# A four-layer transformer on one core: the maxima turned in a bank half of their own, the opening's loads reordered, one activation table for Exp and Ln

## The chip, the cores and the metric

One core of a Trainium2 chip runs the program. The metric is the device time of one execution in microseconds, the median of several runs.

## The reference, cut to what matters

The input is x, 4 batches of 256 tokens with 256 features, a side input `fside` of the same shape and a condition vector per batch. Each of four layers is: scale by a gain, attention, add; scale by a gain, feed-forward, add. The gains depend only on the side input and are what the kernel's class `Gains` computes:

```python
decay = exp(-exp(w)) * (0.5 + 0.5 * tf)
ek = exp(minimum(kf, 30.0)); ekv = ek * vf
nf, df = scan(a = a * decay + ekv_t, b = b * decay + ek_t)   # and nb, db backwards
euk = exp(minimum(u + kf, 30.0))
num = nf + nb - ekv + euk * vf
den = df + db - ek + euk
base = sigmoid(r) * (num / maximum(den, 1e-08))
out = base * (0.8 + 0.2 * tf)
```

Layer 0's attention has 16 heads of 16 features, is causal and works on quantized weights and tokens; layer 3's is the same without the mask and the quantization; layer 1's has 16 heads of 128 features with a window. Layers 1 and 2 have routed experts, whose stores need tensors in device memory that begin as zeros.

## The kernel before, in words

Every stage is a `Block`: each engine gets a list of instructions and all engines meet at its end, SyncE (SP) too. In the tables PE is TensorE, DVE is VectorE, ACT is ScalarE, POOL is GpSimd and PEld TensorE's weight load.

The opening. `load_constants` (L99) issues 14 loads from SP and waits for all. `weights_l0` issues three more. `Gains.prepare` (L134) loads `kT` (the side input, 1 MB), and ACT makes exp(exp(w)), tf (a Sigmoid) and `ek`, DVE `dec`, `rest` and `ekv`. In the same block SP issues 28 stores of zeros and two small ones (`Routed.clear`) and waits until all have landed (L152). Then `alone` (L295) runs two gain pieces in a block of its own.

A gain piece (a layer's half and 128 of the features) is 15 steps, spelled out in `Gains.vector` and `Gains.scalar`. DVE scans forward, ACT scales, DVE scans back and makes `num` and `den`. The quotient is exp(-ln(den)): ACT does Relu, Ln and Exp on `seed` (L276 to L282) in steps 0, 1 and 2 of the next piece, and DVE takes it from step 4 on (L231). Two pieces run alone in the opening, four beside layer 0's attention, eight beside layer 1's, two alone ahead of layer 2 (`gains4`). The attentions host them: after each of their own steps ACT and DVE run the next one or two gain steps, by a fixed share of steps (L722, L754, L1068, L1123).

Attention of layers 0 and 3, `attention_small_heads` (L494). It goes over 32 pairs of heads (8 steps to a batch). In step s TensorE scores pair s + 5 straight (for the maxima, banks 0 to 2) and pair s turned (for the probabilities, banks 3 to 5), and every second step weighs a group of four heads into the lower half of bank 6. DVE takes the maxima of the straight scores, ACT the exponentials of the turned ones. All else goes through bank 7, `spare`, as jobs in one fixed list with the step and the place in it (0 ahead of the scores, 1 behind them): the projections `k`, `q` and `v` of the next batch, `back` (a finished batch's results turned to tokens), and `rows`. A rows job turns a group's maxima (4 x 256) to rows, ACT copies them, and SP places them in `q` by a small DMA, for the turned scores to subtract. A job waits until the one before it has been read out of the bank (L572): `k` and `q` are read by DVE in layer 0 and by ACT in layer 3, `back` by DVE, `rows` by ACT.

Attention of layer 1, `attention_wide_heads` (L900), has 64 slots; in each TensorE scores an item, does projection jobs, turns the probabilities of the item before (L1004, which waits for ACT's L1060) and weighs.

ACT holds one table set at a time; the build puts an `ACT_TABLE_LOAD` ahead of a function that the set in place lacks. Ln's set as it is chosen lacks Exp, and Exp's lacks Ln, so each piece changes twice. The program has 54 such loads.

## Time and profile before

| | us |
|---|---|
| median of 3 runs | 1712.79 (1710.78, 1712.79, 1727.09) |
| the profiled execution | 1704.38 |
| its span, first to last instruction | 1703.1 |
| TensorE busy in the span | 1061.4 (62%) |
| VectorE busy | 981.6 (58%) |
| ScalarE busy | 619.4 (36%) |
| GpSimd busy | 350.0 (21%) |

The rows below come from that one profiled execution; L12 is line 12 of the kernel before. A time in brackets behind an instruction is the idle time of its engine ahead of it, with what ended it. The granted clock is a share of TensorE's 2.4 GHz.

### The profile page before, as it was taken

What the parts mean: (1) busy time and instruction counts of PE and PEld (TensorE: products, weight loads), DVE (VectorE), ACT (ScalarE), POOL (GpSimd) and SP (SyncE); (2) the same over time, 40 slices, a digit from 0 to 9 for tenths busy, and PEclk for the clock granted to TensorE, in tenths of its full rate; (3) what the DMA queues carried; (4) which work ended last, traced back from release to release, by engine and by line L of the source; (5) the groups of instructions that cost most, each with busy time, mean ns of one, the idle gap of its engine ahead of it and who ended that gap; (6) DMA issues with size and microseconds to landing.
All of it is one profiled execution on the core that took longest, in us unless ns stands there. A gap on an engine that the chain in (4) does not pass through costs nothing. (4 is left out here: it accounts for less than half of the span.)

```text
span 1703.1 us, 17508 instructions
## 1 busy us (share of the span) xinstructions
PE 1061.4 (62%) x5548; PEld 675.4 (40%) x5548; DVE 981.6 (58%) x1992; ACT 619.4 (36%) x1376; POOL 350.0 (21%) x288
## 2 busy tenths in 40 slices
PE   0027665388888888887486730515166785788865
PEld 0013433333455454554245530203055574555433
DVE  1654777425888898787373247574944432244256
ACT  1322557101566555657323414101022220144343
POOL 0000000002222222220006700340067771000022
PEclk9996889579999999999688975757579987799787
DMA  8300000300000100000237740006067775100000
GB/s 338 127 0 2 2 3 1 124 0 7 25 13 13 38 1 13 1 1 1 70 136 258 277 182 0 1 0 229 12 178 226 233 224 179 50 2 3 1 1 25
DMA packets 46493, 127.50 MB, mean 75 GB/s; under 512 B 8387, under 2 KB 14235, under 8 KB 44195
## 3 DMA queue, kind: packets, MB, share of 16 engines
q1 hardware_dynamic: 35651, 94.91, 16.2%
q0 software_dynamic: 10752, 31.47, 5.6%
q8 instruction: 46, 0.75, 0.2%
q14 instruction: 44, 0.36, 0.1%
HBM read 94.77 MB, written 31.85 MB: 74 GB/s over the span
## 5 line engine op out<-in xcount | busy, mean ns | idle before, releaser
L1253 POOL DMA_INDIRECT l_moe_got<-routed_rows,l_moe_get x96 | 99.4, 1036 | 248.3 <-DVE l_moe_get L1514 219.5
L1079 POOL TENSOR_TENSOR l_attn_k<-tok 128x512 f32<-128x512 f32 x32 | 51.6, 1613 | 368.5 <-DVE tok L1106 368.5
L1319 PE MATMUL l_moe_banks<-l_moe_xsT,l_moe_wt 128*88 128x128 f32 (+1 forms) x768 | 111.1, 293 | 0.0
L1528 DVE CAST l_moe_put<-l_moe_got 64x1 uint32<-64x1 f32 (+1 forms) x128 | 19.3, 151 | 155.9 <-ACT l_moe_half L1422 98.6
L1262 POOL DMA_INDIRECT routed_out<-l_moe_y,l_moe_put x96 | 95.8, 998 | 41.2 <-issue 23.2
L1319 PEld LDWEIGHTS l_moe_banks<-l_moe_xsT,l_moe_wt 128*88 128x88 f32 (+1 forms) x768 | 100.8, 184 | 0.5 <-issue 0.4
L1415 ACT ACTIVATE l_moe_xsT<-l_moe_banks 128x256 f32<-128x256 f32 x96 | 36.7, 383 | 176.5 <-PE l_moe_banks L1308 175.8
L1046 ACT ACTIVATE l_attn_probs<-l_attn_banks,l_attn_bias 128x128 f32<-128x128 f32 (+1 forms) x128 | 52.6, 417 | 116.7 <-DVE l_attn_bias L1117 116.6
L248 DVE TENSOR_TENSOR_SCAN gains_f<-gains_dec,gains_f 128x256 f32<-128x256 f32 x128 | 89.2, 756 | 0.3
L1106 DVE TENSOR_TENSOR tok<-l_attn_banks,l_attn_sin 64x512 f32<-64x512 f32 x128 | 88.1, 688 | 1.7
L1308 PE MATMUL l_moe_banks<-ident,l_moe_got 128*128 128x128 f32 x192 | 44.2, 315 | 68.2 <-DMA l_moe_got<-routed_rows,l_moe_get 67.8
L750 DVE TENSOR_REDUCE l_attn_top<-l_attn_banks 128x2 f32<-128x512 f32 x64 | 41.3, 687 | 75.9 <-PE l_attn_banks L634 75.5
L1079 POOL TENSOR_TENSOR l_attn_q<-tok 128x512 f32<-128x512 f32 x32 | 46.0, 1437 | 173.8 <-DVE tok L1106 173.8
L634 PE MATMUL l_attn_banks<-l_attn_k,l_attn_q 16*128 16x256 f32 (+1 forms) x512 | 76.0, 420 | 5.0 <-DVE l_attn_top L750 3.9
L1004 PE MATMUL l_attn_banks<-ident,l_attn_probs 128*128 128x128 f32 x192 | 37.2, 308 | 62.7 <-ACT l_attn_probs L1060 62.6
L288 ACT ACTIVATE gains_f<-gains_f,gains_rest 128x255 f32<-128x255 f32 x128 | 56.1, 503 | 46.0 <-DVE gains_f L222 46.0
L642 PE MATMUL l_attn_banks<-l_attn_q,l_attn_k 32*128 32x256 f32 (+1 forms) x512 | 72.0, 402 | 0.7 <-ACT l_attn_probsT L712 0.7
L984 PE MATMUL l_attn_banks<-hT,l1a_w_k 128*128 128x512 f32 x128 | 66.1, 644 | 6.1 <-PEq L315 6.1
L319 ACT ACT_TABLE_LOAD x8 | 10.3, 1283 | 161.2 <-PEq L1228 47.5
L222 DVE TENSOR_TENSOR_SCAN gains_f<-gains_dec,gains_ekv 128x256 f32<-128x256 f32 x64 | 50.1, 835 | 31.5 <-remote 30.8
L1328 PE MATMUL l_moe_banks<-l_moe_wt,l_moe_inner 128*64 128x256 f32 (+1 forms) x256 | 64.8, 416 | 1.2 <-DVE l_moe_inner L1532 1.2
L1004 PEld LDWEIGHTS l_attn_banks<-ident,l_attn_probs 128*128 128x128 f32 x192 | 24.0, 152 | 103.9 <-ACT l_attn_probs L1060 91.4
(334 smaller groups left out, 2703.5 us busy)
## 6 DMA issues: line engine op xcount, KB each, us to landing
l_moe_wt<-in_l_w_e SPq DMA_DIRECT2D x64, 304.0 KB, 3.6
l_moe_wt<-in_l_w_e SPq DMA_DIRECT2D x32, 512.0 KB, 5.2
routed_out<-gains_first_zeros SPq DMA_DIRECT2D x28, 512.0 KB, 14.1
l_moe_wt<-routed_out SPq DMA_DIRECT2D x8, 1024.0 KB, 4.8
l_moe_wt<-routed_out SPq DMA_DIRECT2D x8, 768.0 KB, 6.0
gains_kT<-in_fsideT SPq DMA_DIRECT2D x2, 1024.0 KB, 6.4
l1a_w_q<-in_l_w_q SPq DMA_DIRECT2D x4, 512.0 KB, 5.3
l1a_w_k<-in_l_w_k SPq DMA_DIRECT2D x4, 512.0 KB, 6.9
```

The source lines that it names most:

```text
L248: last = dve.tensor_tensor_scan(state, decay, state, 0.0, ALU.mult, ALU.add)
L288: last = act.activation(state, state, ACT.Copy, scale=self.rest[:, i, ct, b:b + 1])
L634: last = pe.matmul(straight[:, i % 3, cols], q[of, b % 2, g, nt * P:(nt + 1) * P], k[of, b % 2, g, 0:cols.stop - cols.start], start=not ca ...
L642: last = pe.matmul(turned[:, i % 3, cols], k[of, b % 2, g, nt * P:(nt + 1) * P], q[of, b % 2, g, queries], start=not causal, stop=not caus ...
L984: last = pe.matmul(into, w[:, g % 2, ct, n * P:(n + 1) * P], m.hT[:, ct, t], start=ct == 0, stop=ct == CT - 1)
L1004: last = pe.transpose(turned[:, n * P:(n + 1) * P], probs[:, i % 2, n * P:(n + 1) * P], m.ident[:, :])
L1079: pool.tensor_tensor(qk["qk".index(kind)][:, u % 2, h, :], straight[:, n % 2, :], crossed[:, n % 2, :], ALU.add).then_inc(s_pos, 1)
L1106: last = dve.tensor_tensor(pair(crossed[dst, r % 2, :]), pair(x[src, :]), sin[src, :].unsqueeze(1).broadcast_to([64, 2, T]), ALU.mult)
L1253: pool.indirect_dma_start(got[:, u % RING, :], None, routed.rows, bass.IndirectOffsetOnAxis(ap=get[:, u:u + 1], axis=0)).then_inc(gathered ...
L1262: pool.indirect_dma_start(routed.out, bass.IndirectOffsetOnAxis(ap=put[:, u:u + 1], axis=0), y[:, u % STORES, :], None).then_inc(scattered ...
L1319: last = pe.matmul(banks[0:rows_i, 2 + u % 2, n * P:(n + 1) * P], wt[:, u % ring, at:at + rows_i], xsT[:, u % 2, ct, :], start=ct == 0, st ...
L1328: last = pe.matmul(banks[of, 6 + u % 2, 0:C], of_inner[0:n_down, u % 2, of], wt[0:n_down, u % ring, w_in + e * C:w_in + (e + 1) * C], star ...
```

## The change

Four edits. (1) A class `Arrivals` replaces `load_constants`: one list of SP issues, in the first block of `prepare`, with `kT` and three small tiles first and under a semaphore of their own, then the other constants, layer 0's weights, and the zeros. The zeros are waited for after layer 0. TensorE, ACT and DVE wait for the first four. (2) The pieces that ran alone follow in `prepare`'s own block. (3) ACT loads the set that has Exp and Ln ahead of the pieces and of the two attentions that host some, and the seed's steps 0, 1, 2 become 0, 1, 3, the scalings' 1 to 4 become 2, 4, 5, 6. (4) In the small-head attention the maxima are turned into the upper half of bank 6 in steps of their own, outside the list of jobs; the transposes back of the first three batches move from steps 2 and 3 after a batch to 3 and 7.

```diff
+class Arrivals(Stage):
...
+        self.first = [(side, "fsideT"), (m.ones, "ones"), (m.wu, "wu"), (m.condT, "condT")]
+        self.rest = [(m.xT, "xT"), (m.ident, "ident"), (m.ident_b, "ident_b"), (m.mask_causal, "mask_causal"),
+                     (m.mask_window, "mask_window"), (m.mask_turned, "mask_turned"), (m.later, "later"), (m.slot, "slot"),
+                     (m.within, "within"), (m.first, "first"), (m.rank, "rank8")]
...
+    def issue(self, sp, weights):
+        for tile, name in self.first:
+            sp.dma_start(tile[:], self.d[name]).then_inc(self.early, 16)
+        for tile, name in self.rest:
+            sp.dma_start(tile[:], self.d[name]).then_inc(self.late, 16)
+        for (tile, source), loaded in zip(weights.pairs, weights.loaded):
+            sp.dma_start(tile, source).then_inc(loaded, 16)
+        sp.wait_ge(self.zeroed, 1)
+        n = self.m.routed_1.clear(sp, self.zeros, self.d["null_1"], self.filled)
+        n += self.m.routed_2.clear(sp, self.zeros, self.d["null_2"], self.filled)
+        self.n_filled = 16 * n
...
+    def arrive(self, weights):
...
             def _(sp):
...
+                sp.wait_ge(self.late, self.n_late)
+                for loaded in weights.loaded:
+                    sp.wait_ge(loaded, 16)
+
+    def clear(self):
+        with self.nc.Block() as block:
+            @block.sync
+            def _(sp):
+                sp.wait_ge(self.filled, self.n_filled)
...
@@ -131,37 +163,46 @@
...
+    def prepare(self, first, pieces, arrivals=None, weights=None):
...
+        self.done = self.counted = first
+        self.host(pieces)
...
+                def arrived(eng):
+                    if arrivals is not None:
+                        eng.wait_ge(arrivals.early, arrivals.n_early)
+                    else:
+                        eng.wait_ge(loaded, 16)
...
-                    sp.dma_start(kT[:], d["fsideT"]).then_inc(loaded, 16)
-                    if clear:
-                        sp.wait_ge(zeroed, 1)
-                        n = m.routed_1.clear(sp, zeros, d["null_1"], filled) + m.routed_2.clear(sp, zeros, d["null_2"], filled)
-                        sp.wait_ge(filled, 16 * n)
+                    if arrivals is not None:
+                        arrivals.issue(sp, weights)
+                    else:
+                        sp.dma_start(kT[:], d["fsideT"]).then_inc(loaded, 16)
...
                 @block.tensor
                 def _(pe):
+                    arrived(pe)
                     pe.matmul(total[:, :], m.ones[0:64, :], m.condT[:, :], start=True, stop=True).then_inc(tf_sum, 1)
...
+                    arrived(act)
                     act.activation(dw[:, :, :], m.wu[:, 0, :, :], ACT.Exp).then_inc(dw_ready, 1)
                     act.wait_ge(dw_ready, 1)
                     act.activation(dw2[:, :, :], dw[:, :, :], ACT.Exp, scale=-1.0).then_inc(w_ready, 1)
...
                     act.activation(tf[:, :], total[:, :], ACT.Sigmoid).then_inc(tf_ready, 1)
                     act.wait_ge(capped, 1)
                     act.activation(ek[:, :, :], ek[:, :, :], ACT.Exp).then_inc(ek_ready, 1)
+                    act.preload_act_table_set(EXP_AND_LN)
+                    for step in range(self.steps()):
+                        self.scalar(act, step)
 
                 @block.vector
                 def _(dve):
                     own = Tally(dve, own_dve)
                     dve.memset(eps[:, 0:1], -LEAST)
                     dve.memset(eps[:, 1:2], LEAST)
-                    dve.wait_ge(loaded, 16)
+                    arrived(dve)
                     dve.tensor_scalar(ek[:, :, :], kT[:, :, :], 30.0, None, ALU.min).then_inc(capped, 1)
                     dve.wait_ge(tf_ready, 1)
-                    dve.tensor_scalar(self.minus[:, :], tf[:, :], -0.2, -0.8, ALU.mult, ALU.add)
+                    own.link(dve.tensor_scalar(self.minus[:, :], tf[:, :], -0.2, -0.8, ALU.mult, ALU.add))
                     own.link(dve.tensor_scalar(dfac[:, :], tf[:, :], 0.5, 0.5, ALU.mult, ALU.add))
                     dve.wait_ge(w_ready, 1)
                     for b in range(B):
@@ -189,7 +233,8 @@
                                                       op0=ALU.add, op1=ALU.mult))
                     dve.wait_ge(ek_ready, 1)
                     own.link(dve.tensor_tensor(ekv[:, :, :], ek[:, :, :], kT[:, :, :], ALU.mult))
-        self.done = self.counted = first
+                    for step in range(self.steps()):
+                        self.vector(dve, step)
 
     def host(self, pieces):
...
@@ -267,7 +312,7 @@
         base = self.counted
         i, ct = p // 2, p % 2
         inside = n < self.last - self.first
-        if k < 3 and n:
+        if k in (0, 1, 3) and n:
             q = p - 1
             if k == 0:
                 act.wait_ge(self.s_den, q - base + 1)
@@ -280,9 +325,10 @@
             else:
                 act.wait_ge(self.s_log, q - base + 1)
                 act.activation(self.seed[:, :], self.seed[:, :], ACT.Exp, scale=-1.0).then_inc(self.s_seed, 1)
-        if 1 <= k < 5 and inside:
-            which, half = (k - 1) // 2, (k - 1) % 2
-            act.wait_ge(self.s_ahead, 4 * (p - base) + k)
+        if k in (2, 4, 5, 6) and inside:
+            at = (2, 4, 5, 6).index(k)
+            which, half = at // 2, at % 2
+            act.wait_ge(self.s_ahead, 4 * (p - base) + at + 1)
             for b in (2 * half, 2 * half + 1):
                 state = self.f[:, which, b * T:b * T + T - 1]
                 last = act.activation(state, state, ACT.Copy, scale=self.rest[:, i, ct, b:b + 1])
@@ -291,19 +337,6 @@
             if p > base:
                 act.wait_ge(self.s_gain, p - base)
             act.activation(self.z[:, :], self.kT[:, ct, :], ACT.Exp, bias=self.m.wu[:, 1, i, ct:ct + 1]).then_inc(self.s_euk, 1)
-
-    def alone(self):
-
-        with self.nc.Block() as block:
-            @block.vector
-            def _(dve):
-                for step in range(self.steps()):
-                    self.vector(dve, step)
-
-            @block.scalar
-            def _(act):
-                for step in range(self.steps()):
-                    self.scalar(act, step)
 
 
 def apply_condition(nc, m, name, i, tok=False):
...
@@ -523,12 +556,10 @@
             first = PAIRS * (b - 1)
...
-            jobs += [(first + 2 * PAIRS + 2 + nt, 1, "back", b, nt) for nt in range(2)]
-        jobs += [(2 * g - 3, 1, "rows", g // GROUPS, g % GROUPS) for g in range(groups)]
+            jobs += [(first + 2 * PAIRS + 2 + (nt if b == B - 1 else 1 + 4 * nt), 1, "back", b, nt) for nt in range(2)]
...
@@ -571,12 +602,7 @@
                         if n >= 1:
                             wait_read(pe, jobs[n - 1][2:])
                         bank = spare
-                        if what == "rows":
-                            g = GROUPS * b + i
-                            pe.wait_ge(s_top, HG * (g + 1))
-                            for nt in range(2):
-                                last = pe.transpose(bank[0:HG, nt * P:(nt + 1) * P], top[:, g % 2, nt, :], m.ident[:, :])
-                        elif what == "back":
+                        if what == "back":
...
+
+                def turn_maxima(g):
+
+                    pe.wait_ge(s_top, HG * (g + 1))
+                    if g >= 3:
+                        pe.wait_ge(s_kept, g - 2)
+                    if g:
+                        pe.wait_ge(s_maxima_read, g)
+                    for nt in range(2):
+                        last = pe.transpose(maxima[:, nt * P:(nt + 1) * P], top[:, g % 2, nt, :], m.ident[:, :])
+                    last.then_inc(s_maxima, 1)
...
                     pe.wait_ge(s_exp, HG * (g + 1))
                     if g:
                         pe.wait_ge(s_kept, g)
+                    pe.wait_ge(s_maxima_read, min(g + 3, groups))
...
+                    if step % 2 and 0 <= (step + 3) // 2 < groups:
+                        turn_maxima((step + 3) // 2)
                     do_jobs(step, 1)
...
             def _(act):
+                if beside is not None:
+                    act.preload_act_table_set(EXP_AND_LN)
...
+                    if step % 2 and 0 <= (step + 3) // 2 < groups:
+                        g = (step + 3) // 2
+                        act.wait_ge(s_maxima, g + 1)
+                        if g >= 2:
+                            act.wait_ge(s_rows[g % 2], 16 * (g // 2))
+                        act.activation(rows[:, g % 2, :], maxima, ACT.Copy).then_inc(s_maxima_read, 1)
...
-                                dve.wait_ge(s_job, at["rows", (which - 2) // GROUPS, (which - 2) % GROUPS] + 1)
+                                dve.wait_ge(s_maxima, which - 1)
...
+                act.preload_act_table_set(EXP_AND_LN)
...
-        load_constants(nc, m, d)
         with Gains(nc, m, d, "gains") as gains:
-            with weights_l0(nc, d) as w:
-                gains.prepare(True, 0)
-                gains.host(2).alone()
-                w.arrive()
+            with weights_l0(nc, d) as w, Arrivals(nc, m, d, gains.kT) as arrivals:
+                gains.prepare(0, 2, arrivals, w)
+                arrivals.arrive(w)
                 layer0(nc, m, d, w, gains)
+                arrivals.clear()
...
-                gains.prepare(False, 14)
-                gains.host(2).alone()
+                gains.prepare(14, 2)
...
```

The program has 24 table loads after it. Where it moves instructions stands below as the built programs have it.

ScalarE in layer 0's attention at its first hosted seed, before (`l_attn_probsT` is the exponentials, `kept` the weighed values, `gains_seed` the seed):

```order
L712 ACTIVATE l_attn_probsT<-l_attn_banks,l_attn_factor 128x384 x2
L720 ACTIVATE l_attn_kept<-l_attn_banks 128x256
L276 ACTIVATE gains_seed<-gains_z,gains_eps 128x1024
L279 ACT_TABLE_LOAD
L279 ACTIVATE gains_seed<-gains_seed,gains_eps 128x1024
L288 ACTIVATE gains_f<-gains_f,gains_rest 128x255 x2
L712 ACT_TABLE_LOAD
L712 ACTIVATE l_attn_probsT<-l_attn_banks,l_attn_factor 128x384 x2
L671 ACTIVATE l_attn_rows<-l_attn_banks 4x256
L282 ACTIVATE gains_seed<-gains_seed 128x1024
L288 ACTIVATE gains_f<-gains_f,gains_rest 128x255 x2
L712 ACTIVATE l_attn_probsT<-l_attn_banks,l_attn_factor 128x384 x2
```

and after:

```order
L748 ACTIVATE l_attn_probsT<-l_attn_banks,l_attn_factor 128x384 x2
L756 ACTIVATE l_attn_kept<-l_attn_banks 128x256
L321 ACTIVATE gains_seed<-gains_z,gains_eps 128x1024
L324 ACTIVATE gains_seed<-gains_seed,gains_eps 128x1024
L748 ACTIVATE l_attn_probsT<-l_attn_banks,l_attn_factor 128x384 x2
L762 ACTIVATE l_attn_rows<-l_attn_banks 4x256
L334 ACTIVATE gains_f<-gains_f,gains_rest 128x255 x2
L748 ACTIVATE l_attn_probsT<-l_attn_banks,l_attn_factor 128x384 x2
L756 ACTIVATE l_attn_kept<-l_attn_banks 128x256
L327 ACTIVATE gains_seed<-gains_seed 128x1024
L334 ACTIVATE gains_f<-gains_f,gains_rest 128x255 x2
L748 ACTIVATE l_attn_probsT<-l_attn_banks,l_attn_factor 128x384 x2
```

Both loads are gone, and the seed's Exp stands behind one more pair of exponentials and ahead of the scaling.

TensorE in layer 0's attention, from the scores of the third step after a batch, before (L582 turns results back, L578 turns maxima, L593 is a projection):

```order
L657 MATMUL l_attn_banks<-l_attn_probsT,l_attn_v 32x256 x4
L657 MATMUL l_attn_banks<-l_attn_probsT,l_attn_v 32x128 x4
L582 MATMUL l_attn_banks<-ident,l_attn_kept 128x128 x4
L607 MATMUL l_attn_banks<-mask_causal,ident_b 128x384 x2
L621 MATMUL l_attn_banks<-mask_turned,ident_b 128x384 x2
L634 MATMUL l_attn_banks<-l_attn_k,l_attn_q 128x128 x2
L642 MATMUL l_attn_banks<-l_attn_q,l_attn_k 128x256 x2
L634 MATMUL l_attn_banks<-l_attn_k,l_attn_q 128x256 x2
L642 MATMUL l_attn_banks<-l_attn_q,l_attn_k 128x128 x2
L582 MATMUL l_attn_banks<-ident,l_attn_kept 128x128 x4
L578 MATMUL l_attn_banks<-ident,l_attn_top 4x128 x2
L593 MATMUL l_attn_banks<-l0a_xq,l0a_t_qk 128x256 x4
```

and after, the same stretch (L608 turns results back, L630 the maxima, L619 is the projection):

```order
L695 MATMUL l_attn_banks<-l_attn_probsT,l_attn_v 32x256 x4
L695 MATMUL l_attn_banks<-l_attn_probsT,l_attn_v 32x128 x4
L644 MATMUL l_attn_banks<-mask_causal,ident_b 128x384 x2
L658 MATMUL l_attn_banks<-mask_turned,ident_b 128x384 x2
L671 MATMUL l_attn_banks<-l_attn_k,l_attn_q 128x128 x2
L679 MATMUL l_attn_banks<-l_attn_q,l_attn_k 128x256 x2
L671 MATMUL l_attn_banks<-l_attn_k,l_attn_q 128x256 x2
L679 MATMUL l_attn_banks<-l_attn_q,l_attn_k 128x128 x2
L630 MATMUL l_attn_banks<-ident,l_attn_top 4x128 x2
L608 MATMUL l_attn_banks<-ident,l_attn_kept 128x128 x4
L619 MATMUL l_attn_banks<-l0a_xq,l0a_t_qk 128x256 x4
```

Before, one transpose back stood ahead of these scores and one behind them, with the turn of the maxima behind both; now the turn is first and one transpose back follows it.

SP in the opening, before, from layer 0's weights on (the 14 constants stand ahead of these rows, `xT` first, `condT` fifth):

```order
L476 DMA l_w_qk<-in_l_w_qk 128x2048
L476 DMA l_w_v<-in_l_w_v 128x512
L476 DMA l_w_o<-in_l_w_o 128x512
L472 UNCONDITIONAL_BRANCH
L146 UNCONDITIONAL_BRANCH
L148 DMA gains_kT<-in_fsideT 128x2048
L1150 DMA routed_rows<-in_null 16x3072
L1154 DMA routed_out<-gains_first_zeros 128x1024 x12
```

and after, the program's first loads:

```order
L120 DMA gains_kT<-in_fsideT 128x2048
L120 DMA ones<-in_ones 128x128
L120 DMA wu<-in_wu 128x32
L120 DMA condT<-in_condT 64x4
L122 DMA xT<-in_xT 128x2048
L122 DMA ident<-in_ident 128x128
```

The side input has moved from behind all constants and weights to the first place, where `xT` stood; the other constants, the weights and the zeros follow in the same block, with no block's end (the two branches of before) between them.

## Rows read from the trace of the kernel before

**Rows 1.** Busy time by stretch: length, engines' busy us (instructions), TensorE's granted clock, DMA share, GB/s.

```profile
0.00:131.00 131.00, 11.78 (x56) 11.17 (x56) 57.38 (x94) 34.68 (x43) 1.15 (x5) 0.97 0.39 151
...
189.97:227.58 37.61, 25.91 (x264) 15.27 (x260) 29.19 (x66) 21.58 (x41) 0.00 (x0) 0.82 0.01 2
422.00:834.00 412.00, 341.97 (x1227) 201.44 (x1225) 341.28 (x640) 241.96 (x653) 88.72 (x57) 0.94 0.03 11
1005.00:1062.00 57.00, 0.35 (x2) 0.29 (x2) 38.97 (x63) 27.19 (x35) 0.00 (x0) 0.52 0.05 19
...
1519.49:1549.45 29.96, 25.03 (x252) 15.87 (x248) 12.24 (x23) 14.24 (x32) 0.00 (x0) 1.00 0.01 3
```

**Rows 2.** Timeline of the opening: start us, us, instruction, idle before and releaser.

```profile
13.59 0.22 ACT L165 ACTIVATE gains_first_dw<-wu 128x16 f32<-128x16 f32 x1
...
15.56 1.28 ACT L171 ACT_TABLE_LOAD   x1
20.22 1.23 DVE L179 TENSOR_SCALAR gains_ek<-gains_kT 128x2048 f32<-128x2048 f32 x1 [7.76 <-DMA gains_kT<-in_fsideT]
...
21.48 1.91 ACT L171 ACTIVATE gains_ek<-gains_ek 128x2048 f32<-128x2048 f32 x1 [4.64 <-DVE gains_ek L179]
...
56.55 2.44 DVE L222 TENSOR_TENSOR_SCAN gains_f<-gains_dec,gains_ekv 128x256 f32<-128x256 f32 x4 [30.76 <-remote]
```

**Rows 3.** Two DMA issues, and three of the list: count, KB each, us to landing.

```profile
0.74 0.39 SPq L109 DMA_DIRECT2D xT<-in_xT  x1
...
2.60 0.58 SPq L109 DMA_DIRECT2D condT<-in_condT  x1
...
routed_out<-gains_first_zeros SPq DMA_DIRECT2D x28, 512.0 KB, 14.1
xT<-in_xT SPq DMA_DIRECT2D x1, 1024.0 KB, 4.8
...
condT<-in_condT SPq DMA_DIRECT2D x1, 1.0 KB, 3.9
```

**Rows 4.** Timeline of the two pieces alone.

```profile
70.68 1.28 ACT L279 ACT_TABLE_LOAD   x1
...
71.98 1.15 ACT L279 ACTIVATE gains_seed<-gains_seed,gains_eps 128x1024 f32<-128x1024 f32 x1
...
76.39 1.22 DVE L231 SCALAR_TENSOR_TENSOR gains_z<-gains_z,gains_seed 128x1024 f32<-128x1024 f32 x1 [2.23 <-ACT gains_seed L282]
...
94.88 1.23 DVE L231 SCALAR_TENSOR_TENSOR gains_z<-gains_z,gains_seed 128x1024 f32<-128x1024 f32 x1 [6.11 <-ACT gains_seed L282]
```

**Rows 5.** Timeline in layer 0's attention, a batch with a seed.

```profile
195.60 1.28 ACT L712 ACT_TABLE_LOAD   x1
...
195.95 0.58 PE L578 MATMUL l_attn_banks<-ident,l_attn_top 128*4 128x128 f32 x2 [2.75 <-DVE l_attn_k L681]
...
198.25 1.04 PE L593 MATMUL l_attn_banks<-l0a_xq,l0a_t_qk 128*128 128x256 bf16 x4 [1.72 <-ACT l_attn_rows L671]
...
202.19 1.15 DVE L748 TENSOR_REDUCE l_attn_top<-l_attn_banks 128x1 f32<-128x128 f32 x4 [5.12 <-PE l_attn_banks L634]
```

**Rows 6.** Timeline at layer 0's last seed.

```profile
297.12 1.23 DVE L231 SCALAR_TENSOR_TENSOR gains_z<-gains_z,gains_seed 128x1024 f32<-128x1024 f32 x1 [4.44 <-ACT gains_seed L282]
```

**Rows 7.** Timeline in layer 1's attention, TensorE after two of the seeds.

```profile
591.69 0.55 PE L1004 MATMUL l_attn_banks<-ident,l_attn_probs 128*128 128x128 f32 x3 [1.17 <-ACT l_attn_probs L1060]
...
700.18 0.90 PE L1004 MATMUL l_attn_banks<-ident,l_attn_probs 128*128 128x128 f32 x3 [3.59 <-ACT l_attn_probs L1060]
```

**Rows 8.** Timeline of the second preparation.

```profile
1013.02 1.23 DVE L179 TENSOR_SCALAR gains_ek<-gains_kT 128x2048 f32<-128x2048 f32 x1 [7.44 <-DMA gains_kT<-in_fsideT]
```

**Rows 9.** TensorE's waits in a batch of layer 3: total us, times, longest.

```profile
PE l_attn_banks L593 <- ACT l_attn_rows L671: 1.6, 2, 1.2
PE l_attn_banks L578 <- DVE tok L734: 1.4, 1, 1.4
PE l_attn_banks L589 <- ACT l_attn_rows L671: 1.2, 1, 1.2
```

54 lines of the change are left out of this document (23 added, 31 removed).

## The prediction

> **What bounds the kernel now.** I read the stretches first [rows 1]. No engine is busy throughout: the opening (0 to 131 us) has VectorE busy 57 us and TensorE 12, layer 0's attention has VectorE busiest, layer 1's attention has TensorE and VectorE both at 342 of 412 us, the second preparation of the gains (1005 to 1062) is VectorE's alone, and layer 3's attention is TensorE's, 25.0 of 29.96 us. So each part of the change is priced by what its own stretch waits for.
>
> In the opening, VectorE starts on `kT` at 20.22, and its first scan starts at 56.55 after 30.76 us without work [rows 2]. It waits there for the end of a block in which SyncE waits for 28 zero stores of 512 KB [rows 3]. The scans need none of these stores.
>
> In the gain pieces, ScalarE's Ln and Exp each load a table, 1.28 us a time, and VectorE waits 2.23 and 6.11 us for the seed [rows 4]. In layer 0's attention two loads delay the exponentials, and the turn of the maxima waits until VectorE has emptied the spare bank (2.75 us); the next job waits for ScalarE to empty it again (1.72 us), and VectorE ends idle for 5.12 us [rows 5]. Layer 3 shows these bank waits without any gain work beside them [rows 9].
>
> **The opening.** `fsideT` now goes first, where `xT` was: issued at 0.74, and such a megabyte takes 4.8 us, so it lands at 5.5 [rows 3]. The wait is for all of the first four; `condT` was issued fifth at 2.60 and took 3.9 us with nine loads issued behind it. Now it is fourth, issued about 2.1, and there at 6.0 to 6.5; I take 6.3. ScalarE now waits for these four too. Its first table can load before that, but the two for Sigmoid and for Exp can't: from its first Exp at 13.59 to the end of the second of them at 15.56 + 1.28 = 16.84 are 3.25 us [rows 2]. VectorE's cap, which used to be last, takes 1.26 us from start to the big Exp (20.22 to 21.48). So the big Exp starts at 6.3 + 3.3 = 9.6, and 2.0 us of a stall that the transfer hid are now in the open. From that Exp to VectorE's product and its end were 21.48 to 25.79 (56.55 - 30.76), 4.3 us. The scans follow in the same block: 9.6 + 4.3 + 0.1 = 14.0 in place of 56.55, a gain of 42.5 us. The added load of the joint table follows the big Exp and lies beside VectorE's product.
>
> SyncE issues 18 loads ahead of the zero stores and is past them by about 10 us. The stores stand in the block of ScalarE's Exp at 13.59 and were over by 56.55 [rows 2], so they took some 43 us; they will be done by about 52 and hold nothing, as they are waited for only after layer 0. Two things must be true: SyncE has to have issued the last of them before VectorE ends the block, at 52 by the next term, and the attention's small row transfers, some 75 us in, must not queue behind them. Both have room: the issue ends well before the last landing, since one store takes 14.1 us from issue to landing.
>
> The Trainium skill says that on each DMA engine descriptors are consumed in ring order (DMA: Bandwidth & Descriptors, "Queues, rings and completion order"). By that the four early loads don't share their time with what is issued later; the 3.9 us of `condT` agree. Were it otherwise, the rival on this below would hold.
>
> **The one table in the pieces that run alone.** Two pieces run in the opening. Without the loads the first wait of 2.23 goes whole (two loads are 2.57), then the scans ahead of it are last; the second, 6.11, loses the two loads, 2.6: 4.8 us. Start to end 42.5 us becomes 37.7, and the block ends at about 52. The opening in all: 42.5 + 4.8 = 47.3; bounds 40 (the first four land last of all loads, 13 us in) and 49 (they land with `kT`).
>
> The second preparation has the same two waits, 4.8 us, and `kT` arrives there at 1013.02 after 7.44 us of waiting [rows 8]. All three of ScalarE's table loads used to fit into that wait. Now ScalarE waits too, so 2.0 us come back as above: 2.8 us net. Bounds 1 and 5.
>
> 30 of the 54 table loads go. On its row a load costs 1.30 us from its start to the next instruction's (70.68 to 71.98), and ScalarE isn't idle ahead of either [rows 4]. The Trainium skill puts a change of set at 1.28 us and a drain of 1.38, 2.66 in all (ScalarE: Activation LUTs, "What ACT_TABLE_LOAD costs"). The load agrees, the drain isn't there in this trace; with it the table terms would be twice as large. The sum goes by the rows.
>
> **Layer 0's attention.** A batch's eight steps take 37.61 us, with VectorE busy 29.19 [rows 1]. In the new order the next projection needs only VectorE's read of the last one, which was over when the turn began at 195.95; it starts 2.3 us sooner than 198.25. The exponentials ahead no longer stand behind two loads (2.57 us) nor behind the seed's Exp, and the transpose back that sat between has moved to a step where the bank is free. The idle 5.12 us shrinks to about 1.5, and the similar waits later in the batch lose about 2. New is that VectorE's seed product now stands in the same step as ScalarE's Exp; it comes after a reduction, a read and a scan (3.1 us), about what ScalarE's own queue needs (two exponentials, a copy, the Exp). I take 6.0 of the 8.4 us that VectorE leaves. There are two such batches, 12 us. The first batch has no seed work: 3. The last has no projections: 3.4. At the end VectorE waits 4.44 us for the last seed behind two loads [rows 6], which gives 2.6. Sum 21. From below 10 (four times the two loads, nothing from the bank), from above 29 (both batches down to VectorE's 29.2, and 12 from the rest). The weighing now waits for ScalarE's read of the maxima, a short copy behind exponentials that it waits for anyway; TensorE scores meanwhile. If that cover went, it could cost up to the turn's 0.58 us [rows 5] in each of 16 groups, 9 us.
>
> **Layer 1's attention.** Sixteen loads go, 16 x 1.28 = 20.5 us of ScalarE. TensorE is the busiest and waits little. After a seed it waits between 1.17 us, where VectorE's reduction starts no earlier than the table load, and 3.59, where the loads alone decide [rows 7]. For seven pieces between these I take 1.5 each, and take back 0.5 each for the seed that now comes in the step in which VectorE wants it: 7. The eighth ends behind TensorE's last products: nothing. Bounds 0 and 14.
>
> **Layer 3's attention.** No tables; only the bank. In eight steps TensorE waits 1.6 + 1.4 + 1.2 = 4.2 us behind rows and transposes back [rows 9]. The 1.6 and 1.2 are ScalarE's read of the maxima ahead of the next job, and go whole. In place of the 1.4 the projection after the moved transpose waits for VectorE's read of it, about 1.0. So 3.2 a batch: three batches and 0.5 for the last, 10. Bounds 4 and 14 (4.2 everywhere, less what VectorE and ScalarE can't follow).
>
> **Sum.** 47.3 + 21 + 7 + 2.8 + 10 = 88.1 us. The profiled execution took 1704.4 us, 1.3 more than its span, and would take 1616.3. It lies 8.4 us below the median of the three runs, 1712.8, to which the forecast is made: 1624.7, and I say 1624. With all lower bounds (40, 10, 0, 1, 4) the gain is 55 and the time 1658; with all upper ones (49, 29, 14, 5, 14) it is 111 and 1602. They won't all fall on one side.
>
> **The rivals.**
> A. The bank gives nothing, since VectorE in layer 0, with its gain work, and ScalarE in layer 3 are next in line within a few tenths. For it: VectorE at 29.2 of 37.6, and the new same-step seed. Against it: VectorE idle 5.12 us in one piece, and layer 3's VectorE busy only 12.2 of 30 us. Layer 0 then gives 10, layer 3 4: 1641.
> B. The early loads share the engines with the fourteen behind them and arrive at 13 us. For it: the whole of them are ready for all 16 engines at once. Against it: the 3.9 us of `condT`. Opening 40: 1632.
> C. TensorE keeps its clock. It is granted 0.82 in layer 0's batches and 1.00 in layer 3's [rows 1]; the gaps come ahead of the slow stretches. With the gaps closed layer 0 gives 27, layer 1 12, layer 3 14, with 48 and 3: 104 us, 1609.
> D. Slower than before: a TensorE that is busier is granted less of its clock over layer 1, where it has 0.94 and is busy 342 us. The gain of 88 is gone when the granted clock there falls to 0.75: 342 x (0.94 / 0.75 - 1) = 87 us. At 0.70 the kernel takes 1624 + 117 = 1741. For it: nothing but that lower grants exist. Against it: the low grants stand where TensorE is idle (0.52 at 1005), and layer 3 has 1.00 while it is busy five sixths of the time.
> E. The change doesn't do what it says: automatic loads come back beside the joint table. In the built order 24 loads stand, none between Exp and Ln, so this can't be.
> F. The drain of 1.38 us counts where ScalarE is last: some 14 loads on the path, 19 us more, 1605.
>
> **How the numbers follow.** Forecast 0.60, A 0.17, B 0.08, C 0.11, D 0.02, F 0.02. The range goes from just above the limit of all gains, through F and C (1603), to A with 5 us for half of layer 1 (1646). A measurement of this kernel tells about 1%, 17 us, from no change. All cases but D are faster by more; I leave 0.01 for no change, 0.02 for slower, 0.97 for faster.
>
> **What would show it.** The first scan at about 14 us and the first ternary reduction at 52 to 53, 47 us earlier than before, show the opening right. VectorE's seed waits near 0 and 3.5 us show the table. Batches of 31 to 32 us in layer 0 and 27 in layer 3 show the bank; 36 and 29 would be A. If zero stores are still in flight when the block of the pieces ends, SyncE held it, and my opening is too good. A layer 1 longer than its 412 us would mean that the same-step seed costs more than the loads did.

## The result, and the profile after

The changed kernel takes 1599.34 us (median of 4 runs, 1595.69 to 1601.25), the kernel before 1713.62 (median of 4 beside it): a ratio of 0.9316, 95% interval 0.9264 to 0.9368, 114 us less. The forecast was 1624 (1603 to 1646): the direction holds, the time lies below the range. The profiled execution took 1600.57 us (span 1599.2), against 1704.38 before: 103.8 less, where 88.1 were forecast. The profiled execution of one kernel below, the one with the opening alone, was in a slower state (mean clock 0.813), so of its trace only the start, up to the first scan, is used.

The engines in the changed kernel (busy us, share of the span, instructions):

```profile
PE 1041.0 (65%) x5544; PEld 666.9 (42%) x5548; DVE 980.8 (61%) x1992; ACT 578.8 (36%) x1346; POOL 349.2 (22%) x288
```

VectorE does what it did before. ScalarE has 30 instructions fewer, the loads. All that was gained is waiting, and some of TensorE's busy time, though it does the same matmuls. The stretches that answer to [rows 1] (length, then the busy us of TensorE, its weight load, VectorE, ScalarE and GpSimd, TensorE's granted clock, DMA share and GB/s):

```profile
0.00:84.00 84.00, 12.27 (x56) 11.53 (x56) 57.25 (x94) 30.23 (x40) 1.16 (x5) 0.96 0.60 235
140.01:169.95 29.94, 21.00 (x264) 13.11 (x260) 28.37 (x65) 18.56 (x39) 0.00 (x0) 1.00 0.01 2
355.00:750.00 395.00, 336.95 (x1227) 198.78 (x1225) 341.27 (x640) 219.56 (x636) 88.99 (x57) 0.95 0.04 11
1430.89:1456.55 25.66, 23.67 (x249) 15.52 (x245) 11.57 (x20) 14.11 (x32) 0.00 (x0) 1.00 0.01 3
```

The opening has the same 57 us of VectorE in 84 us in place of 131. Layer 0's batch lasts 29.94 us with VectorE busy 28.4: VectorE has almost no idle time left in it. Its 264 matmuls take 21.0 us where they took 25.9 at 0.82. Layer 3's batch lasts 25.66 in place of 29.96, at the same clock.

The opening's timeline, against [rows 2]:

```profile
6.32 0.22 ACT L206 ACTIVATE gains_first_dw<-wu 128x16 f32<-128x16 f32 x1 [4.29 <-DMA condT<-in_condT]
...
8.28 1.28 ACT L212 ACT_TABLE_LOAD   x1
...
9.58 1.91 ACT L212 ACTIVATE gains_ek<-gains_ek 128x2048 f32<-128x2048 f32 x1
...
13.91 1.27 DVE L267 TENSOR_TENSOR_SCAN gains_f<-gains_dec,gains_ekv 128x256 f32<-128x256 f32 x2
```

Every time here was forecast: arrival at 6.3, the big Exp at 9.6, the scan at 14.0. The last of the early four to come is `condT`, and ScalarE's two loads keep VectorE's product back, as the sum had it. The pieces alone, against [rows 4]:

```profile
31.44 1.20 DVE L276 SCALAR_TENSOR_TENSOR gains_z<-gains_z,gains_seed 128x1024 f32<-128x1024 f32 x1
...
47.34 1.22 DVE L276 SCALAR_TENSOR_TENSOR gains_z<-gains_z,gains_seed 128x1024 f32<-128x1024 f32 x1 [3.55 <-ACT gains_seed L327]
...
52.87 2.29 DVE L460 TENSOR_REDUCE l_ternary_part<-l_w_qk 128x1 f32<-128x2048 f32 x1 [1.33 <-PEq L131]
```

The first seed is no longer waited for, the second 3.55 us in place of 6.11, 4.8 us in all. The ternary reduction, the first work of the next stage, starts 47.0 us earlier. The idle time ahead of it is 1.33 us where it was 0.77, in all kernels with the new opening, which is why the stretch of the pieces gives 4.3 and not 4.8.

TensorE's waits in the layer 3 batch, against [rows 9] (total us, times, longest):

```profile
PE l_attn_banks L619 <- DVE tok L776: 1.3, 1, 1.3
```

The two waits for ScalarE's read of the maxima are gone; the 1.4 behind a turn back is 1.3. A wait of 0.7 for VectorE's maxima stands in both kernels.

To find where time went I took the start of the same VectorE or ScalarE instruction in both traces, from one milestone to the next (us):

| Stretch (milestone that ends it) | before | after | change | forecast |
|---|---|---|---|---|
| to the first scan | 56.55 | 13.91 | -42.6 | -42.5 |
| pieces alone (first ternary reduction) | 43.30 | 38.96 | -4.3 | -4.8 |
| ternary weights (layer 0's condition) | 13.19 | 13.20 | 0 | 0 |
| layer 0's attention (next condition) | 215.46 | 194.58 | -20.9 | -21 |
| layer 0's experts (layer 1's first rotation) | 73.39 | 73.88 | +0.5 | 0 |
| layer 1's attention (biased scores of its experts) | 456.88 | 440.23 | -16.7 | -7 |
| layer 1's experts (second `kT`) | 154.25 | 154.19 | -0.1 | 0 |
| second preparation and layer 2's projections | 81.16 | 79.70 | -1.5 | -2.8 |
| layer 2's attention (biased scores) | 84.44 | 88.36 | +3.9 | 0 |
| layer 2's experts (layer 3's first reduction) | 298.24 | 299.20 | +1.0 | 0 |
| layer 3's attention, with turn and output product | 140.19 | 117.21 | -23.0 | -10 |
| the rest | 78.63 | 78.19 | -0.4 | 0 |

Two terms are far off, layer 1 and layer 3. Layer 2, which the change doesn't touch, is 4 us longer. Its windows say why; these are the same instructions, first of before, then of the changed kernel:

```profile
1166.00:1178.60 12.60, 9.62 (x49) 8.86 (x50) 1.58 (x2) 2.77 (x4) 0.00 (x0) 0.64 0.94 346
```

```profile
1082.40:1097.00 14.60, 11.39 (x49) 10.47 (x50) 1.80 (x2) 3.00 (x5) 0.00 (x0) 0.50 0.93 347
```

Forty-nine matmuls take 9.6 us at a granted 0.64 and 11.4 at 0.50. In the profiles of the fifteen kernels this stretch takes either 84.4 to 85.1 us or 87.9 to 88.8, with old and new code on both sides, so it is no effect of the change.

### The profile page after: what moved, and what is told of

It is laid out like the page before. It is cut to its first block and busy times, and to the rows that moved or that the text cites. A ratio compares the mean times of both kernels' runs of the same rounds, so it can differ in the third digit from the quotient of the medians.

```text
span 1599.2 us, 17446 instructions
## 1 busy us (share of the span) xinstructions
PE 1041.0 (65%) x5544; PEld 666.9 (42%) x5548; DVE 980.8 (61%) x1992; ACT 578.8 (36%) x1346; POOL 349.2 (22%) x288
## 5 line engine op out<-in xcount | busy, mean ns | idle before, releaser
L1150 DVE TENSOR_TENSOR tok<-l_attn_banks,l_attn_sin 64x512 f32<-64x512 f32 x128 | 88.1, 688 | 1.7
L352 ACT ACT_TABLE_LOAD x8 | 10.3, 1283 | 163.9 <-PEq L505 51.4
L679 PE MATMUL l_attn_banks<-l_attn_q,l_attn_k 32*128 32x256 f32 (+1 forms) x512 | 68.4, 386 | 0.7 <-ACT l_attn_probsT L748 0.7
L1352 PEld LDWEIGHTS l_moe_banks<-ident,l_moe_got 128*128 128x128 f32 x192 | 24.2, 156 | 101.5 <-DMA l_moe_got<-routed_rows,l_moe_get 95.9
L1021 PE MATMUL l_attn_banks<-l1a_w_v,hT 128*128 128x512 f32 x128 | 64.4, 628 | 0.0
```

The costliest lines, as they stand in the source:

```text
L679: last = pe.matmul(turned[:, i % 3, cols], k[of, b % 2, g, nt * P:(nt + 1) * P], q[of, b % 2, g, queries], start=not causal, stop=not caus ...
L1021: last = pe.matmul(into, m.hT[:, ct, u % 2 * HALF + n * P:u % 2 * HALF + (n + 1) * P], w_v[:, g % 2, ct, :], start=ct == 0, stop=ct == CT - 1)
L1150: last = dve.tensor_tensor(pair(crossed[dst, r % 2, :]), pair(x[src, :]), sin[src, :].unsqueeze(1).broadcast_to([64, 2, T]), ALU.mult)
L1352: last = pe.transpose(banks[:, 4 + u % 2, ct * P:(ct + 1) * P], got[:, u % RING, ct * P:(ct + 1) * P], m.ident[:, :])
```

## The experiments

In the tables, "layer 0" is from the condition to the second quantization (188.0 us before, 165.7 after), "layer 1" and "layer 3" are the stretches above. Each stretch is read in one profiled execution of its kernel. Medians are of 4 runs; each ratio is to runs of the kernel before on the same chip.

**The parts alone.** Three kernels take one part each on top of the kernel before.

Opening alone, shown against the changed kernel (the attention of small heads is that of before, and the other two lines for the table go too):

```diff
-                    act.preload_act_table_set(EXP_AND_LN)
...
-        if k in (0, 1, 3) and n:
+        if k < 3 and n:
...
-        if k in (2, 4, 5, 6) and inside:
+        if 1 <= k < 5 and inside:
```

> Only the opening's part: first loads ahead, scans in the block of the preparation, zero stores waited for after layer 0. Loads of tables, order of the seed's steps and the bank of the maxima are those of before. Theory (the parts add up, the surplus over the forecast belongs to tables and bank): first scan at 13.9 us in place of 56.55, 42.6 us gained and nothing behind it: layer 1's and layer 3's attention take as long as before; 1671 us against a median of 1713.6. Rival (a part of the surplus is the granted clock or another start of the later layers and comes with any shift): layer 3's attention, from its first reduction to its last normalisation, is already 4 us or more shorter than the 129 us of before, and the gain is 48 or more.

Measured: 1679.94 us, 0.9782 (0.9710 to 0.9854). The first scan starts at 13.86. 42.6 us are a ratio of 0.975, inside the interval, but the middle of it is 37 us, and 1671 us were expected. Whether the later layers take as long as before is left open by this run.

Bank alone (the function of the small heads as changed, without its line for the table):

```diff
-        straight, turned, weighed, spare = banks[:, 0:3, :], banks[:, 3:6, :], banks[:, 6, 0:T], banks[:, 7, :]
+        straight, turned, weighed, maxima, spare = banks[:, 0:3, :], banks[:, 3:6, :], banks[:, 6, 0:T], banks[0:HG, 6, T:2 * T], banks[:, 7, :]
```

> Only the maxima's own half bank, ScalarE's copy of them from there and the turns back in their own steps. Theory: a full batch of layer 3 takes 25.7 us as in the changed kernel (29.96 before), because a TensorE that does not stop also starts its matmuls with the weights loaded; layer 3's attention gives 19 to 23 us, layer 0's about 12 (its loads of tables stay), 33 in all: 1680 us. Rival (what was forecast, 3.2 us a batch, is the bank's part, and the rest of layer 3 is the clock): batches of 26.8, layer 3 gives 13, 1688 us.

Measured: 1681.75 us, 0.9821 (0.9748 to 0.9894). A full batch of layer 3 takes 25.70 and 25.67 us, layer 3 in all 117.8 (-22.4), and layer 0 180.8 (-7.3, where 12 were expected).

Tables alone:

```diff
-        if k < 3 and n:
+        if k in (0, 1, 3) and n:
...
-        if 1 <= k < 5 and inside:
+        if k in (2, 4, 5, 6) and inside:
...
+                act.preload_act_table_set(EXP_AND_LN)
```

> Only the joint table of Exp and Ln and the new order of the seed's steps; opening and bank as before. Theory: the two waits of the pieces alone give 4.8 us in the opening and 4.8 in the second preparation (ScalarE's first loads stay hidden behind the transfer there), layer 0's attention 8, layer 1's attention 16.9 as in the changed kernel: 34 us, 1679. Rival (layer 1's surplus hangs on something else): layer 1 gives 7 as forecast, 24 in all, 1689.

Measured: 1686.46 us, 0.9827 (0.9751 to 0.9904). The pieces alone take 38.40 us (-4.9), the second preparation to its condition 48.2 (-4.9), layer 1 440.99 (-15.9), but layer 0 186.8: only -1.2, where 8 were expected, and the median is 7 us above the 1679 of the theory.

So layer 1 hangs on the tables and layer 3 on the bank. In layer 0 as a whole the parts don't add: 7.3 + 1.2 are 8.5, and the changed kernel gives 22.3. The table below shows where.

**The pairs.** Opening and tables with the bank of before (against the changed kernel):

```diff
-        straight, turned, weighed, maxima, spare = banks[:, 0:3, :], banks[:, 3:6, :], banks[:, 6, 0:T], banks[0:HG, 6, T:2 * T], banks[:, 7, :]
+        straight, turned, weighed, spare = banks[:, 0:3, :], banks[:, 3:6, :], banks[:, 6, 0:T], banks[:, 7, :]
...
+        jobs += [(2 * g - 3, 1, "rows", g // GROUPS, g % GROUPS) for g in range(groups)]
```

> The changed kernel with the attention of small heads as before (maxima and turns back through the spare bank): opening and tables. Theory (layer 0's 20.9 us come only when tables and bank go together, because TensorE keeps its clock only when it waits little): layer 0's stretch, first condition to second, is 210 us or more (215.5 before, 194.6 in the changed kernel, 213.4 with the tables alone), layer 3's attention 127 to 129; 1713 - 42.6 - 4.8 - 3 - 16 - 5 = 1642. Rival (the effects add, and the tables give layer 0 the forecast 10 us): layer 0's stretch 205.

Bank and tables on the opening of before (against the changed kernel):

```diff
+        load_constants(nc, m, d)
...
-            with weights_l0(nc, d) as w, Arrivals(nc, m, d, gains.kT) as arrivals:
-                gains.prepare(0, 2, arrivals, w)
+            with weights_l0(nc, d) as w:
+                gains.prepare(True, 0)
+                gains.host(2).alone()
```

> Bank and tables on the opening of before. Theory: layer 0's stretch is 194 to 198 us as in the changed kernel, TensorE's granted clock in its two full batches is 0.95 or more, layer 1's stretch 425, layer 3's 108.5; the median is 1599 + 42.6 - 2 = 1640. Rival (the clock in layer 0 hangs on the shorter opening, that is on what TensorE did 40 us earlier): layer 0's stretch is 205 or more at a clock of 0.9 or less.

Measured: without the bank 1646.24 us, 0.9604 (0.9535 to 0.9673); without the opening 1637.53, 0.9579 (0.9511 to 0.9648). Layer 0 cut at ScalarE's exponentials of the steps 0, 8, 16 and 24 (length in us, and the granted clock of each batch of eight steps; "start" begins at the condition, the last column ends at the quantization; steps 8 to 24 are the two full batches with gain work):

| Kernel | start | 0 to 8 | 8 to 16 | 16 to 24 | from 24 | layer 0 |
|---|---|---|---|---|---|---|
| before | 45.3 | 30.5 at 0.93 | 37.6 at 0.82 | 37.6 at 0.82 | 37.0 at 0.88 | 188.0 |
| bank alone | 44.5 | 28.5 at 0.90 | 32.5 at 0.89 | 31.7 at 0.95 | 43.5 at 0.60 | 180.8 |
| tables alone | 43.6 | 33.2 at 0.81 | 36.2 at 0.86 | 38.0 at 0.82 | 35.9 at 0.70 | 186.8 |
| opening and tables | 43.5 | 37.3 at 0.66 | 38.9 at 0.82 | 37.4 at 0.86 | 35.9 at 0.70 | 193.0 |
| bank and tables | 42.4 | 27.5 at 0.94 | 33.0 at 0.90 | 31.2 at 0.95 | 31.2 at 0.89 | 165.2 |
| all, turns back as before | 43.9 | 28.5 at 0.90 | 35.0 at 0.85 | 34.7 at 0.80 | 30.7 at 0.83 | 172.8 |
| all (the changed kernel) | 44.4 | 28.5 at 0.90 | 29.9 at 1.00 | 31.7 at 0.95 | 31.2 at 0.90 | 165.7 |

Without the bank layer 0 gains nothing, without the opening it gains all, and both medians are within 5 us of the theory's. In two points the theory missed. Without the opening the clock in the two full batches is 0.90 and 0.95, not 0.95 or more in both. And the bank doesn't need the tables for these batches: alone it takes 11.0 us off the two together, as much as bank and tables do, and the tables alone take 1.0. What hides this in the sum is the stretch from step 24 on, which in the one profile of the bank alone takes 43.5 us at a clock of 0.60, 12 more than in the kernels with bank and tables. Only that profile has the bank together with ScalarE's loads, so whether the loads or that execution made it so is open. With the bank of before a change elsewhere costs time in steps 0 to 8, at a lower clock: 33.2 us at 0.81 with the tables, 37.3 at 0.66 with the opening too.

The two full batches of the kernel without the bank, and the second of them in the kernel without the opening:

```profile
148.09:186.98 38.89, 26.91 (x264) 15.62 (x260) 29.20 (x66) 19.07 (x38) 0.00 (x0) 0.82 0.01 2
186.98:224.38 37.40, 26.22 (x264) 15.43 (x260) 29.21 (x66) 18.97 (x38) 0.00 (x0) 0.86 0.01 2
```

```profile
212.13:243.29 31.16, 22.57 (x264) 13.85 (x260) 29.10 (x66) 18.91 (x39) 0.00 (x0) 0.95 0.01 3
```

VectorE is busy 29.2 and 29.1 us in that batch, and TensorE 3.6 us less for the same 264 matmuls. The batch is 6.2 us shorter.

**The turns back.** The changed kernel with the old steps for them:

```diff
-            jobs += [(first + 2 * PAIRS + 2 + (nt if b == B - 1 else 1 + 4 * nt), 1, "back", b, nt) for nt in range(2)]
+            jobs += [(first + 2 * PAIRS + 2 + nt, 1, "back", b, nt) for nt in range(2)]
```

> The changed kernel with both turns back in the steps where they stood before (2 and 3 of the next batch but one in place of 3 and 7); the maxima keep their own half bank. Theory: the second turn back then waits for VectorE's read of the first, about 1.4 us, and the projection in step 4 for its read of the second: layer 3's batch 25.7 goes to 27.5, layer 0's by 1 us, +6 us in all: 1605. Rival (the waits only shift, since one read of 1.3 us is waited for in either order): batches unchanged within 0.3 us, 1600.

Measured: 1607.01 us, 0.9379 (0.9314 to 0.9444), 7.7 above the changed kernel. But the batch of layer 3 takes 26.24 us, not 27.5: the move is worth 0.58 there, and the half bank the other 3.70 of 4.28. Of the 9.6 us by which its profiled execution is the longer one, 7.1 are layer 0's, where 1 us a batch was expected. The wait behind the turn back is there in either order, in layer 3 1.25 us in this kernel.

**Loads or order in layer 1.** The old order of steps with the joint table:

```diff
-        if k in (0, 1, 3) and n:
+        if k < 3 and n:
...
-        if k in (2, 4, 5, 6) and inside:
+        if 1 <= k < 5 and inside:
```

> The changed kernel with the seed's steps in the old order (ScalarE's Relu, Ln and Exp in steps 0, 1, 2 and its scalings in 1 to 4), the joint table kept. Theory (the loads are all that layer 1 gains): layer 1's stretch, first position product to its next condition, stays at 425 to 427 us (442 before), layer 0's and the median within 5 us of 1599. Rival (in the new order the scalings no longer stand behind the seed's Ln and Exp, which lets TensorE's copies through, and this is the part above the forecast): layer 1's stretch is 433 or more, and the median 1608.

And the new order with the loads, in layer 1 alone:

```diff
             def _(act):
-                act.preload_act_table_set(EXP_AND_LN)
-
                 def keep_v(jobs):
```

> The changed kernel without the joint table in layer 1's attention alone, so that 16 loads of tables come back there, in the new order of steps. Theory (the loads are all): layer 1's stretch is 441 to 443 us as before, the median 1615. Rival (the order gives a part): 434 or less, the median 1607.

Measured: old order 1604.61 us, 0.9357 (0.9289 to 0.9426), layer 1 444.7; with the loads 1609.10 us, 0.9403 (0.9320 to 0.9486), layer 1 451.1. The changed kernel has 440.2, before 456.9. So 16 loads cost 10.8 us, 0.68 each, and the order is worth 4.5. The eleven kernels that share the changed kernel's layer 1 take 439.2 to 443.4 us there, so the loads' part is clear of the scatter and the order's hardly: it lies between 1.3 and 5.5. On the stretch in which the expectations are put, the old order took 428.9 and the loads 435.2. My theory that the loads are all was wrong in both, and its rival was half right: neither reached its number (433, 434). With the old order layer 0 seemed 3.4 us shorter, on which the mixed kernel below was built.

**The waits of the preparation split.** ScalarE and TensorE wait for the small inputs, VectorE alone for `kT`:

```diff
-        self.first = [(side, "fsideT"), (m.ones, "ones"), (m.wu, "wu"), (m.condT, "condT")]
+        self.small = [(m.condT, "condT"), (m.ones, "ones"), (m.wu, "wu")]
+        self.side = (side, "fsideT")
...
-                    arrived(dve)
+                    arrived(dve, True)
```

> The changed kernel, in which ScalarE and TensorE wait in the preparation for the three small inputs alone (issued first) and only VectorE waits for kT. Theory (the 2 us of ScalarE's tables behind kT are in the open in both preparations): in the second preparation from kT's cap to the first scan 5.7 us in place of 7.6, 1.9 gained; in the opening kT is issued three loads later, lands at 7.5, and the big Exp starts at 8.8 in place of 9.58, 0.8 gained. 1597 us. Rival (VectorE's cap and product bound it in either order): first scan at 13.9 and 7.6 us as now, 1599 or a little more.

Measured: 1596.83 us, 0.9314 (0.9251 to 0.9378). The first scan comes at 13.70, 0.2 earlier and not 0.8; the two later kernels with split waits have it at 13.23 and 13.37, those without at 13.86 to 14.43, so that 0.2 to 0.7 us are gained there on the changed kernel's 13.91. From the second `kT` to its first scan it takes 5.60 us in place of 7.60, and to layer 2's attention 76.97 in place of 79.70. The second half is the theory's, the first lies between it and the rival. In the median it can't be told from the changed kernel.

Split waits, and the old order in layer 0 alone:

```diff
+        gains.apart = False
         attention_small_heads(nc, m, d, "l0_attn", xq, t_qk, t_v, True, 16 ** -0.5, mean=mean[:, 0:1],
                               beside=gains.host(4))
+        gains.apart = True
```

> The changed kernel with the split waits of the preparation, and the seed's steps in the old order in layer 0's attention alone (there the run with the old order was 3.4 us shorter, and in layer 1 it was 4.5 longer). Theory (both are effects of the order): layer 0's stretch 191 us, layer 1's 440, in all 1593 us. Rival (the 3.4 us were one execution's clock): layer 0's stretch 194 to 195, 1597.

Measured: 1594.51 us, 0.9310 (0.9245 to 0.9374). Layer 0's stretch to the next condition is 193.8 us: the rival. The 3.4 us of the old order were there in one execution (162.0 against 165.6 to 165.9 in five others with either order).

**Does the clock follow what TensorE does?** Each mask of layer 0 written twice, in the kernel without the bank:

```diff
+                            pe.matmul(straight[:, i % 3, 0:width], m.ident_b[:, :], m.mask_causal[:, :], start=True, stop=True)
                             pe.matmul(straight[:, i % 3, 0:width], m.ident_b[:, :], m.mask_causal[:, :], start=True, stop=False)
...
+                            pe.matmul(turned[:, i % 3, 0:width], m.ident_b[:, :], m.mask_turned[:, :], start=True, stop=True)
```

> Opening and tables with the attention of before (as in the run without the bank), where TensorE writes each mask of layer 0 twice: 4 matmuls of 384 columns more in a step, some 0.65 us of it, 5 us a batch, at full clock. Theory (the clock couples the parts: TensorE that waits more is granted less, which makes it late, which makes others wait): the clock in the full batches goes from 0.82 to 0.86 up to 0.95 or more and the batches, 38.9 and 37.4 us without the fill, stay below 38 in spite of 5 us more work. Rival (the clock follows nothing that the kernel does there): the same clock, and batches of 41 us or more.

Measured: 1645.86 us, 0.9593 (0.9525 to 0.9661), the same as without the extra matmuls (1646.24). The same two batches with the masks written twice:

```profile
151.91:192.93 41.02, 30.98 (x296) 18.10 (x292) 29.19 (x66) 19.03 (x39) 0.00 (x0) 0.88 0.01 2
192.93:230.18 37.25, 27.93 (x296) 16.82 (x292) 29.29 (x66) 18.90 (x39) 0.00 (x0) 0.95 0.01 2
```

Both sides missed: the clock rises only from 0.82 and 0.86 to 0.88 and 0.95, one batch is 2.1 us longer, the other as long as it was. In steps 0 to 8 the clock rises from 0.66 to 0.95 and they take 2.2 us less, 35.1 for 37.3, with 32 matmuls more. So the clock does follow what TensorE is given to do, in part. What the clock alone is worth this kernel can't say: the extra matmuls are themselves some 4 us of TensorE's work in a batch (an estimate: 27.93 us busy at 0.95, and 26.22 x 0.86 / 0.95 = 23.7 for the others).

The same question asked where TensorE only waits, at the start of layer 0's attention of the changed kernel:

```diff
+                    if causal and step < 0:
+                        for _ in range(8):
+                            pe.matmul(turned[:, 0, 0:T], m.ident_b[:, :], m.mask_causal[:, 0:T], start=True, stop=True)
                     do_jobs(step, 0)
```

> The changed kernel with eight throwaway matmuls (bf16, 256 columns, into a bank not yet in use) ahead of each of the seven steps in which layer 0's attention starts. Theory (TensorE is granted half its clock there because it waits, and the start is bound by it): the clock from 86 to 112 us goes from 0.50 to 0.8 or more and the stretch from the first condition to the first exponentials, 45.4 us now, loses 4. Rival (a slow clock that is once granted stays for a while whatever TensorE does): the clock stays at 0.5, the fill costs up to its own 0.2 us x 8 a step where no wait hides it, and the stretch grows by 2 to 8 us.

The same 26 us of the changed kernel, and of this one:

```profile
86.00:112.00 26.00, 20.14 (x94) 9.76 (x94) 8.84 (x28) 2.17 (x7) 0.83 (x2) 0.51 0.01 2
```

```profile
86.00:112.00 26.00, 22.03 (x209) 13.96 (x206) 16.04 (x44) 5.83 (x14) 1.01 (x2) 1.00 0.01 3
```

The clock goes from 0.51 to 1.00, and VectorE gets further in the program (44 instructions in place of 28). The first exponentials come at 104.73 in place of 111.51, and layer 0 takes 159.3 us in place of 165.7. The theory stood in the trace. The start, to the first exponentials, gives 6.9 us and steps 0 to 8 another 2.2, but steps 8 to 24 lose 2.8 again, at 0.94 and 0.90 in place of 1.00 and 0.95. The median doesn't show it: 1601.94 us, 0.9324 (0.9243 to 0.9406), one run at 1586.75; the profiled run lost the same 6.5 us again in layer 3, which took 123.7 us in place of 117.2.

**Layer 3's start.** The changed kernel with 28 such matmuls on the idle TensorE in the four stages that apply a condition without turning it:

```diff
+                if not tok:
+                    for _ in range(28):
+                        pe.matmul(fill[:, 0:T], m.ident_b[:, :], m.mask_causal[:, 0:T], start=True, stop=True)
```

> The changed kernel with 28 throwaway matmuls (bf16, 256 columns) on the idle TensorE in each of the four stages that apply a condition without turning it, one of them just ahead of layer 3's attention. Theory (the half clock at the start of layer 3's attention comes of the pause of 6.65 us ahead of it): the first 12 us of its matmuls run at 0.8 or more in place of 0.50, and from its first reduction to its first exponential pass 11 us or less in place of 14 to 21; 4 to 8 us gained, 1593. Rival (the clock there follows what came longer before, the routed experts at 0.83): it stays at 0.50 and the time at 1599.

Layer 3's first 12 us in the kernel with split waits (which leaves the layer as it is), and in this one:

```profile
1377.00:1389.00 12.00, 9.69 (x25) 6.47 (x25) 0.09 (x2) 1.68 (x4) 2.01 (x2) 0.50 0.00 0
```

```profile
1381.00:1393.00 12.00, 9.33 (x46) 6.95 (x47) 2.90 (x5) 2.51 (x6) 2.01 (x2) 1.00 0.00 0
```

Nearly twice the matmuls in the same busy time. In the thirteen kernels without the fill the first eight matmuls of this layer take 3.41 to 3.75 us; in the two with it, 1.97. From the first of them to the first reduction it takes 8.5 to 11.6 us without the fill and 7.1 in both with it. Measured: 1589.48 us, 0.9249 (0.9181 to 0.9317). Its four runs (1584.36 to 1592.58) all lie below the four of the changed kernel. From the first reduction to the first exponentials it takes 13.1 us, not 11 or less. More was gained ahead of it: from layer 2's scores to that reduction it takes 294.3 us, 299.2 in the changed kernel. Of these 4.9 us the first projections above are 4.5; over the kernels without the fill the stretch scatters from 295.1 to 305.7.

All that gained in a trace, together (split waits, both fills):

> The changed kernel with the split waits of the preparation, the fill at the start of layer 0's attention and the fills in the conditions. Theory (they add): 2.7 + 7 + 4 to 8 us, 1582 to 1586. Rival (a clock that is held in one place is granted less in a later one): 1592 or more.

Measured: 1580.11 us (1576.96 to 1586.99), 0.9195 (0.9130 to 0.9261), 2 us below the theory's range and 12 below the rival's. The rival isn't quite out: in the profile layer 0's batch of steps 8 to 16 was granted 0.80, where the changed kernel has 1.00. Its interval lies wholly below the changed kernel's 0.9264 to 0.9368. It is the fastest of all, 19 us below the changed kernel.

## Why the prediction was wrong

In the profiles two terms were far too small: layer 1's attention by 9.7 us and layer 3's by 13.0. The others were within 1.3 us of the forecast, and about 5 us of the gain went back to stretches that the change doesn't touch, 3.9 of it to layer 2's attention. The step from the profile to the median took the rest.

**The opening (47.3)** measured 47.0: the arrival, the big Exp, the product, the scan and the two seeds came as forecast. Rival B, the early loads at 13 us, fell with the arrival at 6.32. One sign of being wrong was itself wrong: zero stores in flight at the end of the pieces' block should have meant that SyncE held it. They were in flight, the last landing at 52.87 (forecast 52) and VectorE's last of the block ending at 51.54. But SyncE had issued the last by 39.6, and the next stage starts the same 1.33 us after the block whether the last store has landed by then or, as in the kernel with filled conditions, 1.1 us later.

**The second preparation (2.8)** was right in its parts: 4.9 us from the two seed waits (the run with the tables alone, where ScalarE's loads stay ahead of `kT`), 3.0 with those loads behind it, so that 1.9 are taken back for the 2.0 forecast. The split waits got them back. In the stretch 1.5 us are left of it, for from the condition to layer 2's attention it takes 30.7 us in place of 29.2, with the first 10 us of its projections granted 0.70 in place of 0.86.

**Layer 0's attention (21) came out at 20.9, but not by the reasons of the sum.** The 12 us for the two full batches were measured at 13.5, nearly all of them the bank's (11.0 alone), while the tables, to whose loads I gave part of them, bring 1.0 alone. Steps 0 to 8 gave 2.0 for 3, the end 5.8 for 6.0, the start 1.0 that had no term, and behind the quantization 1.4 were lost again. That these add up to the forecast is luck. What I left out is TensorE's clock, 0.82 in the batches of before and 1.00 and 0.95 in those of the changed kernel, which takes 3 to 5 us off its busy time in a batch. How much of the gain is the clock's can be read where the clock was low in spite of the bank, in the kernel with all fills (steps 8 to 16):

```profile
130.56:164.36 33.80, 26.58 (x264) 15.93 (x260) 28.64 (x65) 18.79 (x39) 0.00 (x0) 0.80 0.01 2
```

At 0.80 the batch takes 33.8 us: 3.8 less than before at 0.82, which the waits give, and 3.9 more than in the changed kernel at 1.00, which go with the clock. This is one execution. The batch of 31 to 32 was forecast, and 29.9 and 31.7 were found, with VectorE's 29 us as the floor under both.

**Layer 1's attention (7) failed in two steps, 16.7 measured.** One is the mean wait of 1.5 us a piece, from the waits behind two seeds [rows 7]. Those were 1.17 and 3.59, and I took a value near the lower. Counted from the layer's first rotation, VectorE's product with the first seed starts 1.3 us later than before and those with the next seven 1.1, 1.6, 3.2, 6.9, 10.3, 14.1 and 16.7 us earlier. So the first four pieces gave 3.2 us and the last four 13.5, 2.6 of it between the seventh seed and the eighth. The loads' own share is 10.8. The other step is the order: I took back 0.5 us a piece for the seed in VectorE's step, and the order gains 4.5 in all (1.3 to 5.5 by the scatter). Which of its moves gains them was not taken apart; that ScalarE's scalings no longer stand behind Ln and Exp is argued, not shown. TensorE's waits for the normalised probabilities over the stretch, before and after:

```profile
PE l_attn_banks L1004 <- ACT l_attn_probs L1060: 62.6, 33, 4.1
```

```profile
PE l_attn_banks L1046 <- ACT l_attn_probs L1104: 50.7, 29, 4.1
```

**Layer 3's attention (10) was mis-sized too, 23.0 measured.** The mechanism, both waits for ScalarE's read whole and the turn back's hardly, is what the trace shows. Four things were too small. A full batch gives 4.28 us and not 3.2: its waits fall from 4.9 to 2.0 us, and the rest is TensorE's busy time, 25.0 to 23.7. That a matmul right behind another takes less of it, and that this is the weight load, is argued, not shown. The last batch, put at 0.5, gave 3.2. The start up to the first exponentials had no term and gave 2.7. And the stretch behind the last exponentials had none either and gave 3.9, 11.1 us for 15.0 at a clock of 0.85 for 0.50. (The first batch gave 4.6.) The batches of 25.7 stand in every kernel with the bank and the moved turns back, those of 29.9 in every one without, but for one batch of 31.5 at 0.95 in the kernel with the tables alone. The start and the end are in part not the change's: from the first reduction to the first exponentials it takes 13.7 to 21.3 us in the kernels with the new bank and no fill and 14.8 to 18.3 with the old, by the clock granted there, 0.58 to 0.94; the end takes 9.7 to 12.2 us with the new bank, and 15.0 with the old in three profiles of four and 9.8 in the fourth. Over the four profiles with the old bank, the one of before among them, the layer takes 134.2 to 140.2 us, 136.9 in the mean, over the nine with the new one and no fill ahead 116.5 to 123.9, mean 119.3: by these means some 18 us are the bank's, and 5 of the 23 the execution's.

**The 8.4 us from the profiled execution to the median** was the last wrong step. I carried it over. Over 27 timed runs of the kernel before beside these experiments the time goes from 1694.62 us at a mean clock of 0.845 to 1728.01 at 0.823, and only five are shorter than the profiled 1704.38, whose clock of 0.835 is near their middle (0.834). The changed kernel's four runs lie within 5.6 us (0.839 to 0.847), and its profiled one 1.2 above their median. That it scatters less isn't shown: four runs of the kernel with the fill in layer 0 spread over 17.5 us. On the profile's own scale the miss is 15.7 us, in the medians 25.

Of the rivals, A (the bank gives nothing) fell with the batches, E with the loads, of which none stand between Exp and Ln. C, that TensorE keeps its clock, was the nearest in time, 1609, and right for layer 0 in that the clock rises, though the 27 us that it gave there didn't come (20.9); in layer 3's batches the clock was 1.00 before and after, so what the batches gave there came without it, and only the start and the end went with the clock. D did not come: layer 1 has 0.95. F said that a drain doubles the price of a load. Layer 1's 16 loads cost 0.68 us each where they count, less than the 1.28 of the load's own row, and the two waits of the pieces alone gave 4.8 us, as forecast without a drain. The Trainium skill puts each switch at 2.66 us with the drain (ScalarE: Activation LUTs, "What ACT_TABLE_LOAD costs"); the runs here don't bear that out as a cost. The advice of the Trainium skill to use the joint set where exp and ln are both needed (ScalarE: Activation LUTs, "Rules for kernel authors") they do: 54 loads became 24.

## What to carry to other kernels

Price a wait together with the clock of the engine behind it: here half of what a batch gave went with the clock. Compare kernels batch by batch before saying that edits don't add: the bank alone seemed to give layer 0 7.3 us of 22.3, and gave 11.0 of 13.5 in the full batches. Cost every batch of a loop, the ramp at its start and the last one too, and read several executions before carrying an offset between a profile and a median. Where TensorE idles ahead of a stretch that it bounds, throwaway matmuls in the pause are worth a run.

## What the runs showed that I had not expected

28 matmuls of 256 columns in an idle stage take 3.2 us at full clock and 5.7 at half, and what follows them can run at full clock. The first 10 us of matmuls behind the fill were granted 1.00 in layers 1, 2 and 3, where the changed kernel has 0.74, 0.70 and 0.50, but only 0.59 for 0.50 ahead of layer 0's experts. The eight first projections of layer 3 took 1.97 us in place of 3.75. These rows are of the kernel with the filled conditions:

```profile
259.82 5.73 PE L370 MATMUL l_cond_fill<-mask_causal,ident_b 128*128 128x256 bf16 x28 [14.65 <-PEq L509]
...
1376.69 3.22 PE L370 MATMUL l_cond_fill<-mask_causal,ident_b 128*128 128x256 bf16 x28 [1.62 <-PEq L1276]
...
1381.72 1.97 PE L623 MATMUL l_attn_banks<-hT,l3a_w_qk 128*128 128x256 f32 x8 [1.81 <-PEq L349]
```

A clock that was won in one place could be lost in another. The two kernels with the fill at layer 0's start have 0.94 and 0.90, and 0.80 and 0.95, in its two full batches, and lose 2.8 and 3.5 us there of the 9 that the start and steps 0 to 8 give. The six kernels with the new opening, the joint table, the bank and the moved turns back, and no fill at that start, all have 1.00 in the first of these batches. And with the fill in layer 0 alone, layer 3 started at a granted 0.58 and took 6.5 us longer than in the changed kernel. So did the kernel with the split waits and no fill there, so this is a scatter of the start, and not shown to be the fill's doing. With the fill right ahead of it the start took 13.1 and 13.8 us; without it, and with the new bank, 13.7 to 21.3. What decides the clock after the first projection stays open.
